# Another order of the stages on four engines of a graph-attention kernel

### What is the reference?

```python
# x: (32, 256, 512); adj: (256, 256), mostly zero, symmetric, ones on the diagonal
def layer0(h):                       # two graphs from projections, mixed
    z_l, z_g, v = h @ W_lang.T, h @ W_grav.T, h @ W_V.T
    A_l = relu(cosine(z_l, z_l)) * not_eye * adj
    A_g = exp(-relu(dist2(z_g, z_g)) / (2 * sigma**2)) * not_eye * adj
    K = w * A_l / rowsum(A_l) + (1 - w) * A_g / rowsum(A_g)
    return (K @ v) @ W_O.T
def layer12(x, wq, wk, bm):          # attention over the 512 columns
    q, k = wq @ x, wk @ x
    att = softmax(leaky_relu(q[None, :] + k[:, None]), axis=-1)
    return relu(adj @ (x @ att.T) + bm[:, None])
def layer3(x):
    return adj.T @ x + bias
x = layernorm(x + layer0(x))
x = layernorm(x + layer12(x, wq1, wk1, bm1))
x = layernorm(x + layer12(x, wq2, wk2, bm2))
x = layernorm(x + layer3(x))
```

### What does the change do?

The lists of TensorE, ScalarE, VectorE and GpSimd are written in another order from the fold of the weights on; SyncE's list (the loads and stores), the stages, buffers and banks are the same. On ScalarE and VectorE the drains of the first projection (ZL.0.*) are placed between the splits of weights (WS, WG). On TensorE, from layer 1 on, YA and YB of a half stand together in most places, and a U stage stands behind most QK stages. Of the lists of ScalarE and VectorE only the beginning and the end are shown.

```diff
 ORDERS = {
     "PE": """
-    ZL.0.0 ZL.0.1 ZL.0.2 ZL.0.3 WO.0.0 WO.0.1 WO.0.2 WO.0.3 GL.0.0 ZG.0.0 ZG.0.1 V.0.0 V.0.1 V.0.2 V.0.3 ZG.0.2 ZG.0.3
+    ZL.0.0 ZL.0.1 ZL.0.2 ZL.0.3 WO.0.0 WO.0.1 WO.0.2 WO.0.3 ZG.0.0 GL.0.0 ZG.0.1 V.0.0 V.0.1 V.0.2 V.0.3 ZG.0.2 ZG.0.3
     GL.0.1 GG.0.0 RB.0.0 GG.0.1 HB.0.0 RB.0.1 ZL.1.0 ZL.1.1 ZL.1.2 HB.0.1 GL.1.0 KT.0.0 ZL.1.3 ZG.1.0 KT.0.1 KV.0.0
-    KV.0.1 GL.1.1 RB.1.0 ZG.1.1 ZG.1.2 ZG.1.3 YA.0.0.1 GG.1.0 YA.0.0.0 RB.1.1 HB.1.0 GG.1.1 YB.0.0.0 HB.1.1 V.1.0
-    V.1.1 QK.0.0.0 V.1.2 QT.0.0.0 V.1.3 KT.1.0 YB.0.0.1 KT.1.1 KV.1.0 QK.0.0.1 KV.1.1 U.0.0.0.0 DEN.0.0.0 QT.0.0.1
-    U.0.0.0.1 YA.1.0.0 YB.1.0.0 U.0.0.1.0 QK.1.0.0 YA.1.0.1 YB.1.0.1 QK.1.0.1 QT.1.0.0 DEN.0.0.1 QT.1.0.1 U.0.0.1.1
-    YA.0.1.0 U.1.0.0.0 YB.0.1.0 U.1.0.0.1 QK.0.1.0 DEN.1.0.0 QT.0.1.0 DEN.1.0.1 U.1.0.1.0 YA.0.1.1 U.1.0.1.1 U.0.1.0.0
-    YB.0.1.1 U.0.1.0.1 QK.0.1.1 YA.1.1.0 DEN.0.1.0 QT.0.1.1 YB.1.1.0 QK.1.1.0 YA.1.1.1 DEN.0.1.1 QT.1.1.0 U.0.1.1.0
-    YB.1.1.1 U.0.1.1.1 QK.1.1.1 U.1.1.0.0 QT.1.1.1 DEN.1.1.0 L3.0.0 U.1.1.0.1 DEN.1.1.1 U.1.1.1.0 U.1.1.1.1 L3.0.1
+    ZG.1.1 GL.1.1 ZG.1.2 ZG.1.3 RB.1.0 GG.1.0 KV.0.1 HB.1.0 GG.1.1 RB.1.1 V.1.0 HB.1.1 YA.0.0.0 YB.0.0.0 V.1.1
+    QK.0.0.0 V.1.2 QT.0.0.0 V.1.3 KT.1.0 YA.0.0.1 YB.0.0.1 KV.1.0 KT.1.1 QK.0.0.1 U.0.0.0.0 KV.1.1 DEN.0.0.0 QT.0.0.1
+    U.0.0.0.1 YA.1.0.0 YB.1.0.0 YA.1.0.1 YB.1.0.1 QK.1.0.0 U.0.0.1.0 QT.1.0.0 QK.1.0.1 U.0.0.1.1 QT.1.0.1 DEN.0.0.1
+    U.1.0.0.0 YA.0.1.0 YB.0.1.0 DEN.1.0.0 U.1.0.0.1 YA.0.1.1 QK.0.1.0 U.1.0.1.0 YB.0.1.1 DEN.1.0.1 QT.0.1.0 U.1.0.1.1
+    QK.0.1.1 U.0.1.0.0 QT.0.1.1 DEN.0.1.0 U.0.1.0.1 YA.1.1.0 YB.1.1.0 YA.1.1.1 YB.1.1.1 QK.1.1.0 U.0.1.1.0 QT.1.1.0
+    DEN.0.1.1 U.0.1.1.1 QK.1.1.1 U.1.1.0.0 DEN.1.1.0 QT.1.1.1 U.1.1.0.1 L3.0.0 U.1.1.1.0 DEN.1.1.1 U.1.1.1.1 L3.0.1
     L3.1.0 L3.1.1
     """,
...
     "ACT": """
-    XT.0.0 WL.0.0 XT.0.1 WL.0.1 XT.0.2 WL.0.2 XT.0.3 WL.0.3 WS.0.0 WS.0.1 WS.0.2 WS.0.3 SM.0.0 WG.0.0 ZL.0.0 WG.0.1
-    WG.0.2 WG.0.3 ZL.0.1 ZL.0.2 ZL.0.3 WO.0.0 WO.0.1 WO.0.2 WO.0.3 GL.0.0 ZG.0.0 ZG.0.1 V.0.0 V.0.1 V.0.2 V.0.3 XT.1.0
...
-    QK.0.1.1 XB.1.1.1 TB.0.1.1 DEN.0.1.0 YB.1.1.0 QK.1.1.0 YA.1.1.1 DEN.0.1.1 TB.1.1.0 STA.0.1.0 YB.1.1.1 NRM.0.1.0
-    QK.1.1.1 TB.1.1.1 DEN.1.1.0 STA.0.1.1 L3.0.0 L3N.0.0 DEN.1.1.1 NRM.0.1.1 STA.1.1.0 NRM.1.1.0 STA.1.1.1 NRM.1.1.1
-    L3.0.1 L3N.0.1 L3.1.0 L3N.1.0 L3.1.1 L3N.1.1
+    XT.0.0 WL.0.0 XT.0.1 XT.0.2 WL.0.1 WL.0.2 WL.0.3 XT.0.3 WS.0.0 WS.0.1 ZL.0.0 WS.0.2 WS.0.3 ZL.0.1 WG.0.0 ZL.0.2
+    WG.0.1 WG.0.2 WG.0.3 ZL.0.3 WO.0.0 WO.0.1 WO.0.2 ZG.0.0 WO.0.3 ZG.0.1 V.0.0 V.0.1 GL.0.0 V.0.2 SM.0.0 V.0.3 XT.1.0
...
+    YA.1.1.0 YB.1.1.0 YA.1.1.1 YB.1.1.1 QK.1.1.0 TB.1.1.0 STA.0.1.0 XB.1.1.0 DEN.0.1.1 NRM.0.1.0 XB.0.1.1 QK.1.1.1
+    XB.1.1.1 DEN.1.1.0 TB.1.1.1 L3.0.0 STA.0.1.1 STA.1.1.0 DEN.1.1.1 L3N.0.0 NRM.0.1.1 NRM.1.1.0 STA.1.1.1 NRM.1.1.1
+    L3.0.1 L3.1.0 L3N.0.1 L3N.1.0 L3.1.1 L3N.1.1
...
     "DVE": """
-    WL.0.0 WL.0.1 WL.0.2 WL.0.3 WS.0.0 WS.0.1 WS.0.2 WS.0.3 SM.0.0 WG.0.0 SM.0.1 WG.0.1 WG.0.2 WG.0.3 ZL.0.0 ZL.0.1
-    ZL.0.2 ZL.0.3 WO.0.0 WO.0.1 WO.0.2 WO.0.3 GL.0.0 ZG.0.0 ZG.0.1 V.0.0 V.0.1 V.0.2 V.0.3 GL.0.1 ZG.0.2 ZG.0.3 GG.0.0
...
-    AV.0.1.1.1 QM.1.1.0 QK.1.1.0 RES.0.1.0 STA.0.1.0 AV.1.1.0.0 NRM.0.1.0 AV.1.1.0.1 QM.1.1.1 RES.0.1.1 QK.1.1.1
-    STA.0.1.1 AV.1.1.1.0 AV.1.1.1.1 L3.0.0 RES.1.1.0 NRM.0.1.1 STA.1.1.0 L3N.0.0 NRM.1.1.0 RES.1.1.1 STA.1.1.1
-    NRM.1.1.1 L3.0.1 L3.1.0 L3N.0.1 L3N.1.0 L3.1.1 L3N.1.1
+    WL.0.0 WL.0.1 WL.0.2 WL.0.3 WS.0.0 WS.0.1 ZL.0.0 WS.0.2 WG.0.0 WS.0.3 WG.0.1 ZL.0.1 WG.0.2 ZL.0.2 WG.0.3 WO.0.0
+    WO.0.1 SM.0.0 ZL.0.3 WO.0.2 ZG.0.0 WO.0.3 GL.0.0 ZG.0.1 V.0.0 V.0.1 V.0.2 V.0.3 SM.0.1 GL.0.1 ZG.0.2 ZG.0.3 RB.0.0
...
+    AV.0.1.1.1 QM.1.1.0 STA.0.1.0 QK.1.1.0 AV.1.1.0.0 AV.1.1.0.1 QM.1.1.1 RES.0.1.1 QK.1.1.1 NRM.0.1.0 STA.0.1.1
+    AV.1.1.1.0 RES.1.1.0 AV.1.1.1.1 L3.0.0 STA.1.1.0 NRM.1.1.0 NRM.0.1.1 L3N.0.0 RES.1.1.1 STA.1.1.1 L3.0.1 NRM.1.1.1
+    L3.1.0 L3N.0.1 L3N.1.0 L3.1.1 L3N.1.1
     """,
     "POOL": """
-    XT.0.0 XT.0.1 XT.0.2 XT.0.3 WS.0.0 WS.0.1 WS.0.2 WS.0.3 XT.1.0 XT.1.1 XT.1.2 XT.1.3 ZL.1.0 ZL.1.1 ZL.1.2 ZL.1.3
-    ZG.1.0 ZG.1.1 ZG.1.2 ZG.1.3 V.1.0 V.1.1 V.1.2 DS.0.0.0 V.1.3 DS.0.0.1 DS.1.0.0 DS.1.0.1 DS.0.1.0 DS.0.1.1 DS.1.1.0
+    XT.0.0 XT.0.1 XT.0.2 XT.0.3 WS.0.0 WS.0.1 WS.0.2 WS.0.3 XT.1.0 XT.1.1 XT.1.2 XT.1.3 ZL.1.0 ZL.1.1 ZG.1.0 ZL.1.2
+    ZL.1.3 ZG.1.1 ZG.1.2 ZG.1.3 V.1.0 V.1.1 DS.0.0.0 V.1.2 V.1.3 DS.0.0.1 DS.1.0.0 DS.1.0.1 DS.0.1.0 DS.0.1.1 DS.1.1.0
     LB.0.0 DS.1.1.1 LB.0.1 LB.1.0 LB.1.1
     """,
```

More of the change, by code:

```diff
@@ L35 @@
     "ACT": """
-    XT.0.0 WL.0.0 XT.0.1 WL.0.1 XT.0.2 WL.0.2 XT.0.3 WL.0.3 WS.0.0 WS.0.1 WS.0.2 WS.0.3 SM.0.0 WG.0.0 ZL.0.0 WG.0.1
-    WG.0.2 WG.0.3 ZL.0.1 ZL.0.2 ZL.0.3 WO.0.0 WO.0.1 WO.0.2 WO.0.3 GL.0.0 ZG.0.0 ZG.0.1 V.0.0 V.0.1 V.0.2 V.0.3 XT.1.0
-    XT.1.1 ZG.0.2 ZG.0.3 GL.0.1 XT.1.2 XT.1.3 HB.0.0 HE.0.0 ZL.1.0 ZL.1.1 ZL.1.2 HB.0.1 HE.0.1 KT.0.0 GL.1.0 ZL.1.3
-    ZG.1.0 KT.0.1 KV.0.0 KV.0.1 ZG.1.1 KVN.0.1 KVN.0.0 XB.0.0.1 YA.0.0.1 ZG.1.2 ZG.1.3 GL.1.1 XB.0.0.0 YA.0.0.0 HB.1.0
-    HE.1.0 HB.1.1 YB.0.0.0 V.1.0 HE.1.1 QK.0.0.0 V.1.1 V.1.2 TB.0.0.0 KT.1.0 V.1.3 YB.0.0.1 KT.1.1 KV.1.0 KVN.1.0
@@ L41 @@
-    QK.0.0.1 DEN.0.0.0 KV.1.1 TB.0.0.1 KVN.1.1 YA.1.0.0 XB.1.0.1 YB.1.0.0 XB.1.0.0 STA.0.0.0 NRM.0.0.0 YA.1.0.1
-    QK.1.0.0 YB.1.0.1 TB.1.0.0 QK.1.0.1 DEN.0.0.1 TB.1.0.1 XB.0.1.0 YA.0.1.0 STA.0.0.1 NRM.0.0.1 YB.0.1.0 QK.0.1.0
-    DEN.1.0.0 TB.0.1.0 DEN.1.0.1 XB.0.1.1 YA.0.1.1 STA.1.0.0 NRM.1.0.0 YB.0.1.1 STA.1.0.1 NRM.1.0.1 XB.1.1.0 YA.1.1.0
-    QK.0.1.1 XB.1.1.1 TB.0.1.1 DEN.0.1.0 YB.1.1.0 QK.1.1.0 YA.1.1.1 DEN.0.1.1 TB.1.1.0 STA.0.1.0 YB.1.1.1 NRM.0.1.0
-    QK.1.1.1 TB.1.1.1 DEN.1.1.0 STA.0.1.1 L3.0.0 L3N.0.0 DEN.1.1.1 NRM.0.1.1 STA.1.1.0 NRM.1.1.0 STA.1.1.1 NRM.1.1.1
@@ L46 @@
-    L3.0.1 L3N.0.1 L3.1.0 L3N.1.0 L3.1.1 L3N.1.1
+    XT.0.0 WL.0.0 XT.0.1 XT.0.2 WL.0.1 WL.0.2 WL.0.3 XT.0.3 WS.0.0 WS.0.1 ZL.0.0 WS.0.2 WS.0.3 ZL.0.1 WG.0.0 ZL.0.2
+    WG.0.1 WG.0.2 WG.0.3 ZL.0.3 WO.0.0 WO.0.1 WO.0.2 ZG.0.0 WO.0.3 ZG.0.1 V.0.0 V.0.1 GL.0.0 V.0.2 SM.0.0 V.0.3 XT.1.0
+    XT.1.1 ZG.0.2 ZG.0.3 GL.0.1 XT.1.2 XT.1.3 HB.0.0 ZL.1.0 HE.0.0 ZL.1.1 HB.0.1 ZL.1.2 HE.0.1 KT.0.0 ZL.1.3 ZG.1.0
+    GL.1.0 KT.0.1 ZG.1.1 ZG.1.2 ZG.1.3 KV.0.0 GL.1.1 HB.1.0 KVN.0.0 HE.1.0 YA.0.0.0 HB.1.1 V.1.0 KV.0.1 YB.0.0.0
@@ new lines @@
+    HE.1.1 QK.0.0.0 V.1.1 V.1.2 KVN.0.1 TB.0.0.0 KT.1.0 YA.0.0.1 YB.0.0.1 V.1.3 XB.0.0.1 QK.0.0.1 KT.1.1 XB.0.0.0
+    KV.1.0 DEN.0.0.0 TB.0.0.1 KVN.1.0 KV.1.1 KVN.1.1 YA.1.0.0 YB.1.0.0 YA.1.0.1 YB.1.0.1 XB.1.0.0 STA.0.0.0 QK.1.0.0
+    TB.1.0.0 QK.1.0.1 NRM.0.0.0 DEN.0.0.1 TB.1.0.1 YA.0.1.0 STA.0.0.1 YB.0.1.0 NRM.0.0.1 DEN.1.0.0 YA.0.1.1 STA.1.0.0
+    QK.0.1.0 NRM.1.0.0 YB.0.1.1 DEN.1.0.1 TB.0.1.0 XB.0.1.0 XB.1.0.1 QK.0.1.1 TB.0.1.1 DEN.0.1.0 STA.1.0.1 NRM.1.0.1
+    YA.1.1.0 YB.1.1.0 YA.1.1.1 YB.1.1.1 QK.1.1.0 TB.1.1.0 STA.0.1.0 XB.1.1.0 DEN.0.1.1 NRM.0.1.0 XB.0.1.1 QK.1.1.1
@@ L47 @@
+    XB.1.1.1 DEN.1.1.0 TB.1.1.1 L3.0.0 STA.0.1.1 STA.1.1.0 DEN.1.1.1 L3N.0.0 NRM.0.1.1 NRM.1.1.0 STA.1.1.1 NRM.1.1.1
+    L3.0.1 L3.1.0 L3N.0.1 L3N.1.0 L3.1.1 L3N.1.1
     """,
     "DVE": """
-    WL.0.0 WL.0.1 WL.0.2 WL.0.3 WS.0.0 WS.0.1 WS.0.2 WS.0.3 SM.0.0 WG.0.0 SM.0.1 WG.0.1 WG.0.2 WG.0.3 ZL.0.0 ZL.0.1
-    ZL.0.2 ZL.0.3 WO.0.0 WO.0.1 WO.0.2 WO.0.3 GL.0.0 ZG.0.0 ZG.0.1 V.0.0 V.0.1 V.0.2 V.0.3 GL.0.1 ZG.0.2 ZG.0.3 GG.0.0
-    RB.0.0 GG.0.1 HB.0.0 RB.0.1 EG.0.0 HB.0.1 GL.1.0 KT.0.0 EG.0.1 KT.0.1 KV.0.0 KV.0.1 RB.1.0 GL.1.1 KVN.0.1 KVN.0.0
@@ L57 @@
-    STA.0.1.1 AV.1.1.1.0 AV.1.1.1.1 L3.0.0 RES.1.1.0 NRM.0.1.1 STA.1.1.0 L3N.0.0 NRM.1.1.0 RES.1.1.1 STA.1.1.1
-    NRM.1.1.1 L3.0.1 L3.1.0 L3N.0.1 L3N.1.0 L3.1.1 L3N.1.1
+    WL.0.0 WL.0.1 WL.0.2 WL.0.3 WS.0.0 WS.0.1 ZL.0.0 WS.0.2 WG.0.0 WS.0.3 WG.0.1 ZL.0.1 WG.0.2 ZL.0.2 WG.0.3 WO.0.0
+    WO.0.1 SM.0.0 ZL.0.3 WO.0.2 ZG.0.0 WO.0.3 GL.0.0 ZG.0.1 V.0.0 V.0.1 V.0.2 V.0.3 SM.0.1 GL.0.1 ZG.0.2 ZG.0.3 RB.0.0
+    GG.0.0 HB.0.0 RB.0.1 GG.0.1 EG.0.0 HB.0.1 KT.0.0 EG.0.1 GL.1.0 KT.0.1 KV.0.0 RB.1.0 GL.1.1 GG.1.0 KV.0.1 KVN.0.0
@@ new lines @@
+    HB.1.0 GG.1.1 RB.1.1 EG.1.0 HB.1.1 QM.0.0.0 KVN.0.1 QK.0.0.0 EG.1.1 AV.0.0.0.0 KT.1.0 AV.0.0.0.1 QM.0.0.1 QK.0.0.1
+    KT.1.1 KV.1.0 KVN.1.0 KV.1.1 RES.0.0.0 KVN.1.1 STA.0.0.0 AV.0.0.1.0 QM.1.0.0 QM.1.0.1 AV.0.0.1.1 QK.1.0.0 QK.1.0.1
+    NRM.0.0.0 AV.1.0.0.0 AV.1.0.0.1 RES.0.0.1 STA.0.0.1 AV.1.0.1.0 AV.1.0.1.1 QM.0.1.0 NRM.0.0.1 RES.1.0.0 STA.1.0.0
+    QK.0.1.0 AV.0.1.0.0 QM.0.1.1 AV.0.1.0.1 NRM.1.0.0 QK.0.1.1 RES.1.0.1 STA.1.0.1 AV.0.1.1.0 RES.0.1.0 NRM.1.0.1
+    AV.0.1.1.1 QM.1.1.0 STA.0.1.0 QK.1.1.0 AV.1.1.0.0 AV.1.1.0.1 QM.1.1.1 RES.0.1.1 QK.1.1.1 NRM.0.1.0 STA.0.1.1
```

### What did one profiled run look like?

How to read it: one execution, slowest core, us unless ns; L and a number is a source line. 1 busy time by engine, 2 the same in 40 slices (tenths; PEclk the granted TensorE clock), 3 DMA queues, 4 the chain that set the end, 5 groups by cost and what they waited for, 6 DMA issues and landing times.

```text
span 255.6 us, 3225 instructions; the slowest of 8 cores (253.6 to 256.4 us)
## 1 busy us (share of the span) xinstructions
PE 230.6 (90%) x1096; PEld 168.6 (66%) x1096; DVE 161.7 (63%) x393; ACT 112.1 (44%) x251; POOL 76.5 (30%) x60
## 2 busy tenths in 40 slices
PE   0699999999999999999999998999996899999940
PEld 0588898899999799998865655554553555444410
DVE  0698743215957693175977565856961775998993
ACT  2766421114445216745524667327346342444252
POOL 0792000005242402302660124462300619256300
PEclk9999999999999999999999999999999589999995
DMA  5999300003000000000050000000000000002017
GB/s 138 348 278 279 121 0 0 3 0 85 3 0 3 0 0 3 0 4 0 14 191 0 0 3 1 0 0 1 3 0 0 1 0 0 0 0 82 1 67 180
DMA packets 6607, 11.54 MB, mean 45 GB/s; under 512 B 1216, under 2 KB 1856, under 8 KB 6592
## 3 DMA queue, kind: packets, MB, share of 16 engines
q1 hardware_dynamic: 6592, 11.35, 14.6%
HBM read 9.25 MB, written 2.10 MB: 44 GB/s over the span
## 4 chain that ended last, share of the span: by engine, by line
PE 80%; DVE 10%; issue 3%; ACT 3%; DMA 3%; SPq 0%; DVEq 0%
PE bank_p L421 20%; PE bank_g L421 13%; PE bank_y L587 12%; PE bank_u L613 11%; PE bank_p L613 5%; PE bank_g L613 5%; PE bank_y L623 3%; DMA att<-in_w_l 3%; PE bank_u L421 2%; PE bank_y L531 1%; PE bank_u L631 1%; DVE att L988 1%; DVE x_late L1027 1%; PE bank_p L456 1%; DVE grav L921 1%
## 5 line engine op out<-in xcount | busy, mean ns | idle before, releaser
L613 PE MATMUL bank_u<-att,y_out 128*128 128x512 f32 x64 | 28.8, 592 | 0.0
L1057 POOL TENSOR_TENSOR den_sum<-att 128x512 f32<-128x512 f32 x8 | 11.5, 1440 | 56.9 <-DVE att L988 56.9
L988 DVE TENSOR_SCALAR att<-k_exp,ab 128x512 f32<-128x512 f32 x32 | 22.2, 750 | 8.8 <-ACT k_exp L769 7.2
L1079 POOL TENSOR_TENSOR xt_l<-xt_in,xt_h 128x512 fp32r<-128x512 f32 x6 | 7.8, 1311 | 48.4 <-ACT xt_h L673 48.4
L587 PE MATMUL bank_y<-aq,x_late 128*128 128x258 f32 x64 | 17.7, 431 | 3.3 <-ACT inv_den_bc L780 1.9
L613 PEld LDWEIGHTS bank_u<-att,y_out 128*128 128x128 f32 x64 | 11.9, 190 | 12.2 <-issue 12.0
L1070 POOL TENSOR_TENSOR z_l<-z_whole,z_h 128x512 fp32r<-128x512 f32 x8 | 10.3, 1288 | 31.2 <-ACT z_whole L696 31.2
L723 ACT ACTIVATE log_var<-mean_var,eps_col 128x2 f32<-128x2 f32 x16 | 4.7, 292 | 33.8 <-DVE mean_var L952 12.3
L421 PE MATMUL bank_g<-z_h 128*128 128x256 f32 x64 | 18.5, 290 | 0.0
L587 PEld LDWEIGHTS bank_y<-aq,x_late 128*128 128x128 f32 x64 | 13.2, 213 | 7.8 <-issue 5.8
L421 PE MATMUL bank_g<-z_h,z_l 128*128 128x256 f32 x64 | 18.1, 283 | 0.0
(11 more groups left out here) (189 smaller groups left out, 600.8 us busy)
## 6 DMA issues: line engine op xcount, KB each, us to landing
xt_in<-in_xt SPq DMA_DIRECT2D x6, 256.0 KB, 6.3
att<-in_w_l SPq DMA_DIRECT2D x4, 256.0 KB, 7.2
x<-in_w_o SPq DMA_DIRECT2D x4, 256.0 KB, 6.5
x<-in_w_v SPq DMA_DIRECT2D x4, 256.0 KB, 8.2
wg_stage<-in_w_g SPq DMA_DIRECT2D x4, 256.0 KB, 8.4
x<-in_xn SPq DMA_DIRECT2D x2, 512.0 KB, 6.0
x_late<-in_xn SPq DMA_DIRECT2D x2, 512.0 KB, 4.4
out<-x SPq DMA_DIRECT2D x4, 256.0 KB, 2.9
```

What stands on the lines that cost most here:

```text
L613: mm = pe.matmul(b.t[:], y_out[pair][:, h, i, y_cols(layer, ot)], att[n][:, i, :], start=i == 0, stop=i == KD - 1)
L988: nc.vector.tensor_scalar(att[n][:, i, :], k_exp[n][:], ab[:, pair, h, 0, i:i + 1], ab[:, pair, h, 1, i:i + 1], mult, vmax).then_inc(att_v ...
L1057: pool_own.link(pool, nc.gpsimd.tensor_tensor(den_sum[n][:], att[n][:, 0, :], att[n][:, 1, :], ALU.add))
L1079: nc.gpsimd.tensor_tensor(xt_l[:, c, :], xt_stage(pair, c), f32(xt_h[:, c, :]), ALU.subtract).then_inc(xt_lo.sem, 1)
```

### What were the times without the change?

| | |
|---|---|
| time, median of 2 | 258.8 us (258.56 to 259.04) |
| profiled execution, its own time | 258.29 us |
| span of the slowest core (core 6) | 256.4 us |
| spans of the 8 cores | 253.6 to 256.4 us |
| TensorE matmul busy | 230.6 us (90%) |
| VectorE busy | 161.7 us (63%) |
| ScalarE busy | 112.1 us (44%) |
| GpSimd busy | 76.5 us (30%) |

### Did it help?

Change in run time: -3.7%.

| | before | after |
|---|---|---|
| time, median | 259.2 us (10 runs) | 249.3 us (11 runs) |
| ratio to before | | 0.9634 (0.9611 to 0.9656) |
| span of the slowest core in the profiled execution | 256.4 us | 246.9 us |
| median span of the cores of each die | 254.5 and 254.7 us | 245.3 and 245.4 us |
| TensorE matmul busy, slowest core | 230.6 us | 226.5 us |

The kernel is 3.7% faster.

A forecast was written before the change was run, and what follows sets the result against it. The prediction took TensorE to bound the kernel and summed 258.8 - 4.5 (maximum step) - 1.0 (other waits) - 0.4 (tail) = 252.9 us, with 249.5 to 256.5 us in 8 of 10 cases.

The forecast's parts named there:

- What bounds the kernel: From 36 to 236 us TensorE is busy 193.2 of 200 us; only waits, lost clock and tail can be won.
- The waits of layer 2: TensorE between 193 and 207 us: 3.6 us of waits and 2.7 us of clock, together 6.3 us; 4.5 us expected back.
- The round trip: Maximum step, from QK to its QT: about 2 us that TensorE waits out, to be covered by a 3.4 us U stage.
- The other waits: TensorE's remaining 3.2 us of waits: 1 us expected back, as the same U behind QK stands in the earlier layer.
- The tail: Behind TensorE's work, 20.4 us: L3.0.1 moves into VectorE's wait for the last inverse deviation, winning 0.4 us.
- The front: Weight splits between the first drains hide under the fold, where TensorE is busy throughout: 0 gain.
- The other side: Late splits or drains starve TensorE; 3 us of new idle and as much low clock eat the gain, about 259 us.

### Why was the prediction right in direction and too small?

The main cause of the gain: in layers 1 and 2 TensorE no longer waits out the short round trips over VectorE and ScalarE that each attention needs (maximum of the scores, its spread, the exponential of k), because its list has other work there. With only the late lists in the new order the kernel took 249.7 us, with only the front lists 258.8 us, beside 258.1 us for the kernel before and 249.3 us for the new one. Two places in the lists are each needed for the gain. With six U stages put ahead of QK instead of behind it, the kernel took 255.2 us; with two QK stages put between the Y products of the two halves instead of behind them, 255.2 us; with both, 259.9 us.

Two parts of the gain were not tried on their own. The largest single wait before, 1.9 us for ScalarE to drain the bank that the sums of an attention (DEN) share with the Y products, went with the late lists, and no later kernel brought it back. In the new list a U stage stands between that DEN and the next Y products, but that this is what covers the drain is read from the lists and not shown. And the kernel with both places undone lost the gain by partly other waits: 2.6 us for the maximum instead of 1.5 us, and none for that bank.

- **What bounds the kernel.** The prediction said that TensorE does, and that only waits, lost clock and tail can be won. That held: on a core that kept its clock and began at the same time, TensorE's waits behind the first load fell from 7.8 to 0.8 us ahead of the tail, the stretch behind the last U product.
- **The waits of layer 2.** The prediction took 6.3 us of waits and lost clock between 193 and 207 us and expected 4.5 us back. The mechanism was right, the size too small. On the core with the same start 3.6 us of idle time became 0.35 us, one wait for the exponential of k. Of the 2.7 us that were called clock, 0.2 us are restarts, as at full clock eight of these matmuls take 1.98 us behind a wait and 1.90 us in an unbroken row. The clock itself cost 2.6 us of busy time (165.8 us on cores 3 and 6, 163.2 us on the other six, from the first spread of `cols`, a stage of layer 0 at 63 to 65 us, to the end of the last U product); from 203.1 to 207.0 us core 6 was granted 0.53, mostly the lower of the two levels (1.2 of 2.4 GHz). It did not come again on any core: the 32 Y matmuls of that place take 7.12 us in a row on all eight. So the slowest core, 6, had about 5.9 us back there, and the six that kept the clock 3.3 us.
- **The round trip.** The prediction said about 2 us from QK to QT, covered by a U stage of 3.4 us. With U taken out of the way it is 1.15 us from the start of the spread of the maximum to the start of the spread of k, of which TensorE idles 0.89 us. It is covered as was said.
- **The other waits.** The prediction expected 1 us back of the other 3.2 us of waits. In the stretch from 120 to 180 us alone 2.4 us of idle time became 0.0. This term was too small by more than half: I had read that the same pattern returns in layer 1 and still gave it a third.
- **A term that was missing.** A wait costs more than its idle time, and the sum had nothing for it. In the kernel before, eight Y matmuls (line 587) behind a wait are followed by the next operation 1.82 us after their start (193.48 to 195.30 us on core 5), in an unbroken row 1.74 us; and the single matmul ahead of a wait runs out its 0.27 us, where in an unbroken row the next one starts 0.10 us behind its start (196.74 and 196.84 us after). Together this is an estimate of some 0.25 us for each wait. Nine waits fewer on this core went with 2.7 us less busy time for the same matmuls, 0.3 us for each. With two QK stages put between the Y products of the halves, five waits came back on the cores that kept the clock and the busy time of the stretch rose from 160.5 to some 161.7 us, 0.2 us for each. The Trainium skill, "TensorE: Matmul & The Clock Gate", section "Step-by-step: what each phase is for", says that the drain of one matmul overlaps the fill of the next and that a single one can't hide its drain. The rows agree.
- **The slowest cores.** From core 6 before to core 7 after the span fell by 9.5 us. The stretch from the first spread of `cols` to the end of the last U product fell by 10.3 us (172.6 to 162.2 us): 5.4 us of waits, 2.6 us of clock and 2.4 us of restarts. What lies ahead of it and behind it took back 0.9 us, with the first matmul 1.7 us later.
- **The tail.** The prediction said that moving L3.0.1 into VectorE's 0.41 us wait gives 0.4 us. The wait went from the tail (one of the same kind and length stands ahead of it, at 222.30 us), but the tail grew by 0.4 us, from 20.05 to 20.44 us. The pair of scalar_tensor_tensor of the last statistics stage (STA) takes 2.42 us after and 1.63 us before, as GpSimd's bias additions now run beside it: 0.8 us more, less the 0.4 us of the wait, make the 0.4 us. The rows are, after and then before, on core 5:

```profile
218.81 1.41 DVE L1005 SCALAR_TENSOR_TENSOR x_late<-xt_in,neg_bm,x_late 128x512 f32<-128x512 f32 x2
...
225.25 2.42 DVE L1005 SCALAR_TENSOR_TENSOR x_late<-u,neg_bm,x_late 128x512 f32<-128x512 f32 x2
...
227.08 2.94 POOL L1088 TENSOR_TENSOR x_late<-x_late,bias_bc 128x512 f32<-128x512 f32 x2
```

```profile
226.88 2.42 DVE L1005 SCALAR_TENSOR_TENSOR x_late<-xt_in,neg_bm,x_late 128x512 f32<-128x512 f32 x2
227.11 1.64 POOL L1088 TENSOR_TENSOR x<-x,bias_bc 128x512 f32<-128x512 f32 x1 [2.81 <-DVE x L937]
...
232.08 2.50 POOL L1088 TENSOR_TENSOR x_late<-x_late,bias_bc 128x512 f32<-128x512 f32 x2 [1.65 <-DVE x_late L937]
232.76 1.48 DVE L997 TENSOR_TENSOR u<-bank_p,inv_den_bc 128x512 f32<-128x512 f32 x2 [0.82 <-PE bank_p L613]
...
234.16 1.63 DVE L1005 SCALAR_TENSOR_TENSOR x_late<-u,neg_bm,x_late 128x512 f32<-128x512 f32 x2
```

  Before, GpSimd ends at 234.58 us, 0.4 us into the pair; after, its additions (another from 225.56 us) run beside all of the pair but its first 0.3 us. The pair one stage earlier is the check: after, with GpSimd idle, it takes 1.41 us; before, beside additions, 2.42 us. In the single instructions of these pairs the cost looks like a wait for the end of GpSimd's addition: one that starts ahead of an addition takes 0.74 us, one that starts with 0.42 us of it left 0.97 us, with 1.17 us left 1.72 us (with the old end of the lists), with 1.21 us left 1.76 us, each time what is left and 0.55 us. The Trainium skill, "GPSIMD Engine Reference", section "Specifications", states that GpSimd's interfaces to SBUF, the on-chip memory, are shared with VectorE and that VectorE's instructions with two inputs in SBUF contend with it. The trace agrees: this instruction has two such inputs and slows down, while the division ahead of it, with one input in a bank, takes 1.48 us beside the additions in both. With the old end of the lists behind the new rest the pair is slow as well (2.38 us) and the tail is 20.73 us, so the new end did win 0.3 us, and the new order ahead of it cost more than that. A reading that was not tried on its own: before, VectorE waits 0.82 us for the last products (the row at 232.76 us), so that GpSimd's additions start 0.7 us ahead of the division and are nearly over when the pair begins; with the new order ahead of it that wait is gone, and with the old end they start 0.06 us behind the start of the division.
- **The front.** The prediction gave it 0. With the front alone the ratio is 1.0035 (1.0002 to 1.0067): no gain, if anything a little loss.
- **The other side.** The forecast's way to 259 us was a late drain that starves TensorE. It did not come. The one new wait is that for cols in the front, 0 to 0.8 us by core.

The sum was 5.9 us and the measured gain is 9.5 us. Too little stood in it for the waits of both layers, and nothing for the restarts, which were worth 2.4 to 2.7 us; what it had for the tail had the wrong sign. The time of 249.3 us lies 0.2 us below the range that was given.

### What carries over to other kernels?

On an engine that is busy 90% of the time and bounds the kernel, list each short wait with the stage that others need back, and put there the longest independent stage that is ready; here each wait cost 0.2 to 0.3 us more in restarts, and on some cores waits of 1.85 and 1.93 us cost a fall of the clock too. Two measures against the same round trip need not be alternatives, as here each alone kept less than half of the gain: undo each before one is given the credit. When the bounding engine finishes earlier, look again at the engines that share a resource in the tail.

### What was not expected of the hardware?

- The same waits cost the clock on some cores only. In the kernel before all cores have waits of 0.5, 1.9, 0.7 and 0.5 us between 193 and 203 us; the eight matmuls behind the last take 1.98 us on six cores, 3.65 us on core 3 and 3.78 us on core 6. With two QK stages put between the Y products of the two halves, a wait of 1.85 us and one of 0.48 us leave 16 matmuls at 3.72 us on four cores and at 5.22 to 5.41 us on four others. So the price of such a wait differs by core, and the slowest core sets the time.
- Many short waits did not cost the clock: with the U stages ahead of QK the slowest core waits ten times between the first load and the tail, 0.9 us at the longest, and the mean granted clock of the eight cores is 0.990 to 0.995.
- With all 8.9 us won on TensorE, the start still spreads the cores: the first load ends 7.4 to 10.0 us after the span's start, and the latest two cores (3 and 7) have the longest spans, 246.8 and 246.9 us against 245.0 to 245.6 us.
